# VectorE keeps each row tile in the step of its weighing, and copies the second half of the projections one step later

**Trace summary.** The page is one execution under the profiler, slowest core; times in us unless marked ns, Lnnn a source line. Parts: engine busy times, 40 slices in busy tenths (PEclk is TensorE's granted clock), DMA queues, the critical chain, the costliest instruction groups (busy, mean ns, idle before and its releaser), DMA issues.

```text
span 839.8 us, 22584 instructions
## 1 busy us (share of the span) xinstructions
PE 734.7 (87%) x9486; PEld 471.8 (56%) x9572; DVE 651.5 (78%) x1212; ACT 593.6 (71%) x558; POOL 509.1 (61%) x275
## 2 busy tenths in 40 slices
PE   2568889988988999899989998999899988589898
PEld 2334456555655665566547655665566655566455
DVE  7897888888788888878887879887887877565702
ACT  5876678777876887678767976886788988444310
POOL 1101776678568766866687668667867878833200
PEclk9768999999999999999999999999999999899999
DMA  9997679999987899789979996998899999882002
GB/s 282 389 425 284 174 176 189 197 158 180 197 189 169 163 204 198 157 161 205 203 152 188 192 200 153 179 210 177 167 212 224 210 233 218 189 152 50 1 26 76
DMA packets 332197, 157.59 MB, mean 188 GB/s; under 512 B 308288, under 2 KB 317376, under 8 KB 330048
## 3 DMA queue, kind: packets, MB, share of 16 engines
q1 hardware_dynamic: 332096, 156.14, 85.4%
HBM read 70.65 MB, written 14.16 MB: 101 GB/s over the span
## 4 chain that ended last, share of the span: by engine, by line
PE 59%; DVE 15%; POOL 9%; issue 6%; DMA 5%; ACT 4%; SPq 2%; DVEq 0%; POOLq 0%; ACTq 0%
PE aux_ps L1163 5%; PE aux_ps L1144 5%; POOL work L555 5%; PE aux_ps L1174 5%; DMA work<-work 4%; DVE work L888 4%; PE scores_ps L1247 4%; PE scores_ps L1248 4%; PE aux_ps L1178 4%; PE aux_ps L1316 3%; PE acc_ps L1216 3%; PE acc_ps L1214 3%; PE acc_ps L1215 3%; PE scores_ps L1249 3%; PE acc_ps L1270 2%
## 5 line engine op out<-in xcount | busy, mean ns | idle before, releaser
L555 POOL TENSOR_TENSOR work<-work 128x1024 f16<-128x1024 f32 x128 | 272.0, 2145 | 30.6 <-DMA work<-work 28.9
L592 POOL TENSOR_TENSOR work<-work 128x1024 f16<-128x1024 f32 x64 | 154.4, 2412 | 134.8 <-ACT work L712 134.7
L708 ACT ACTIVATE work<-scores_ps 128x1024 f32<-128x1024 f32 x128 | 130.5, 1020 | 124.3 <-PE scores_ps L1249 113.2
L871 DVE CUSTOM_DVE_ANT_0 aux_ps<-aux_ps,masks 128x1024 f32<-128x1024 f32 x120 | 147.0, 1232 | 53.3 <-PE aux_ps L1163 52.9
L888 DVE CUSTOM_DVE_ANT_0 work<-aux_ps,masks 128x1024 f32<-128x1024 f32 x128 | 156.0, 1219 | 20.5 <-POOL work L555 12.1
L712 ACT ACTIVATE work<-work 128x1024 f16<-128x1024 f32 x128 | 135.3, 1057 | 11.6
L1270 PE MATMUL acc_ps<-values,work 128*128 128x65 f16 x1024 | 122.6, 195 | 14.3 <-DVE head_out L911 7.4
L636 ACT ACTIVATE work<-work,row_shift 128x2048 f32<-128x2048 f32 x64 | 127.2, 1987 | 0.0
L1274 PE MATMUL acc_ps<-values,work 128*128 128x65 f16 x1024 | 122.9, 197 | 0.0
L1272 PE MATMUL acc_ps<-values,work 128*128 128x64 f16 x1024 | 122.3, 194 | 0.0
L1270 PEld LDWEIGHTS acc_ps<-values,work 128*128 128x128 f16 x1024 | 98.4, 100 | 41.4 <-issue 13.6
(11 more groups left out here) (168 smaller groups left out, 1438.1 us busy)
## 6 DMA issues: line engine op xcount, KB each, us to landing
masks<-mask_rows SPq DMA_DIRECT2D x83, 512.0 KB, 4.3
work<-in_adj_dram SPq DMA_DIRECT2D x16, 1024.0 KB, 8.6
mask_rows<-packs SPq DMA_DIRECT2D x8, 512.0 KB, 6.8
mask_rows<-masks SPq DMA_DIRECT2D x8, 512.0 KB, 5.8
heads_kept<-head_out SPq DMA_DIRECT2D x28, 128.0 KB, 4.2
work<-work SPq DMA_TRANSPOSE x192, 4.3
work<-in_x_dram SPq DMA_DIRECT2D x4, 512.0 KB, 5.4
packs<-in_x_dram SPq DMA_DIRECT2D x4, 512.0 KB, 4.5
```

The source lines that it names most:

```text
L555: g_.tensor_tensor(row_lo_sb[:, cols], row_prob(r)[:, cols], row_hi_sb(r)[:, cols], ALU.subtract).then_inc(row_lo, 1)
L592: g_.tensor_tensor(prob_lo(n), prob(s), prob_hi(n), ALU.subtract).then_inc(lo_pool, 1)
L871: v.tensor_tensor_reduce(out=aux_flat(n), in0=aux_flat(n), in1=rows[:, half * HALF:(half + 1) * HALF], scale=1.0, scalar=-3e38, op0=ALU.ad ...
```

**Timings so far.**

- median of 3 runs: 845.22 us (842.62 to 846.93)
- the profiled execution: 841.5 us, span 839.8 us
- mean granted clock of TensorE: 0.961
- PE busy: 734.7 us, 87%
- DVE busy: 651.5 us, 78%
- ACT busy: 593.6 us, 71%
- POOL busy: 509.1 us, 61%
- the chain that ended last: PE 59%, DVE 15%, POOL 9%

**Task.**

```
h = relu(layernorm(x))
adj1 = maximum(adj, eye)
q, k, v = h @ Wqs, h @ Wks, h @ Wvs            # per head, 2048 x 64
scores = q @ k.T / 8 + 0.01 * eye - 1e16 * (1 - adj1)
x = x + sum over heads of softmax(scores) @ v @ Wo
h = relu(layernorm(x))
a_norm = dis[:, None] * adj * dis[None, :]     # dis = (row sums of adj + 1e-8) ** -0.5
x = x + (a_norm @ h) @ W.T + b
```

**Modification.** DVE keeps a weighed row in the odd step of its weighing, behind the drains of that step's first two jobs and the evacuation, and no longer at the start of the next step. In step 1 this is ahead of the copies of the first half of the projections, in step 3 ahead of the drain of the second half. DVE's three copies of the second half move from the end of step 4 to the end of step 5, behind that step's two maxima. POOL's own copies stay in steps 2 and 4.

```
-TO_EXP, TO_HI, TO_LOW, TO_TURN_HI, TO_TURN_LO, TO_WEIGH, TO_KEEP = 1, 2, 3, 3, 4, 7, 8
+TO_EXP, TO_HI, TO_LOW, TO_TURN_HI, TO_TURN_LO, TO_WEIGH, TO_KEEP = 1, 2, 3, 3, 4, 7, 7
...
-            PACK_AT = {1: (0, False), 4: (1, False)}
+            PACK_AT = {1: (0, False), 5: (1, False)}
...
                     jobs = JOBS_AT[n] if s < ST else []
-                    for r in rows_at(n, TO_KEEP):
-                        keep_row(r)
                     for one in jobs[0:1]:
                         drain(*one)
...
                     if s == LAG - 1 and h >= 1:
                         dve.wait_ge(pv_done, h * ST)
                         evacuate(h - 1, NCB - 1)
+                    for r in rows_at(n, TO_KEEP):
+                        keep_row(r)
                     for k in splits_at(s) if last else ():
                         split_heads(k)
```

**Estimate beforehand.** PE was taken to set the pace, in lockstep with DVE through the two aux buffers. The sum was 845.2 - 7.4 - 2 + 12.6 = 848.4 us, predicted as 849 us, with a range from 834 to 859.

**After the run.** The kernel now needs 2.5% more time.

The changed kernel took 865.45 us (863.84 to 867.85, 4 runs) against 844.55 us of the kernel before in the same comparison: a ratio of 1.0248, 95% interval 1.0208 to 1.0289. It is slower by 21 us, above the stated range.

What follows compares the result with a forecast made beforehand.

Steps and rivals of the forecast that it cites:

- The kept row: Step 1: row kept ahead of DVE's copies; PE's 7.4 us of waits nearly vanish, about 2 us more from the last head.
- The collision of the copies with POOL: Step 5, behind the maxima: DVE's three copies meet POOL's two 2.1 us subtractions, taking about 5 us instead of 3.3.
- 0.4 us a head given back by the kept row ahead of the drain in step 3: Step 3: keeping the row ahead of the projections gives DVE 0.4 us back, set against the longer copies.
- PE's wait moves to step 7: PE's 17.5 us of waits for the maxima, about 2.5 us a head, don't go away but move to step 7.
- It grows by some 1.8 us a head: PE's moved wait, put at step 7, gets longer by some 1.8 us a head: 7 x 1.8 = 12.6 us.

**Why the prediction was wrong.**

The prediction said 849 us: a gain of 9.4 us from the kept row, and a loss of 12.6 us from the copies that meet POOL. It had the parts and their signs right and sized the second at less than half: the kept row alone gained 10.4 us, the copies alone lost 27.6 us.

**The main cause.** The three copies of the projections' second half, moved behind the maxima of step 5, meet POOL. The first waits for a copy of POOL, the other two for one of POOL's two subtractions of 2.1 us each, and together they hold back the row drains of step 6. PE stands idle for 4.6 us a head, ahead of its third fill of step 6, the column fill, which turns the column maxima into a row and needs the buffer of the first row half. Its granted clock falls to 0.50 (1.2 GHz) for the matmuls behind. With only the copies moved the kernel took 872.9 us, with only the row kept earlier 835.0 us, against 845.4 us before and 865.5 us with both.

The times of one head's stretch on DVE, worked out from start times in the timelines and averaged over the seven heads, in us. "PE kept busy" is the changed kernel with 120 small matmuls of PE in its wait, "POOL's subtraction behind" the changed kernel in which POOL's subtraction of step 5 starts only after the three copies:

| | before | kept row alone | both, as changed | PE kept busy | POOL's subtraction behind |
|---|---|---|---|---|---|
| the three copies | 3.28 | 3.28 | 5.26 | 5.27 | 1.86 |
| projections' drain (step 3) to first row half (step 6) | 12.98 | 13.14 | 15.08 | 15.09 | 14.07 |
| first to second row half | 2.95 | 3.25 | 2.96 | 2.96 | 2.91 |
| second row half to first maximum (step 7) | 2.08 | 2.15 | 2.35 | 2.09 | 2.35 |
| first to second maximum (step 7) | 2.97 | 2.83 | 4.77 | 3.35 | 4.49 |
| mean granted clock over all of this | 0.94 | 0.90 | 0.83 | 0.97 | 0.85 |

From the kept row alone to the changed kernel the four stretches grow by 1.94 - 0.29 + 0.20 + 1.94 = 3.79 us, times seven 26.5 us. That is most of the 30 us between the medians and of the 34 us between the two profiled executions; the rest lies outside these stretches, and no run explains it. By these rows about half is the delay of the drains, and the 1.94 us of it is what the copies grew by (5.26 - 3.28 = 1.98 us). The other half comes in step 7, behind the wait. In that stretch it goes with the slower clock. How much of it counts in the time of the kernel is not shown: with PE kept busy the clock was about as high as in the kernel before, and the time fell from 865.5 to 860.5 us only.

**The kept row: right.** Predicted were 7.4 us from PE's wait in step 2 and about 2 us from the last head. Alone it gave 10.4 us, and PE's wait for the kept row was gone from the trace.

**The collision of the copies with POOL: right, in mechanism and size.** Predicted were about 5 us for the three instead of 3.3; measured were 5.26 on average and 5.5 in most heads. With POOL's subtraction held back until they were done, two of the three took 0.42 us again and the kernel took 856.2 us instead of 865.5.

**0.4 us a head given back by the kept row ahead of the drain in step 3: wrong.** With the kept row alone the stretch from that drain to step 6 grew from 12.98 to 13.14 us. DVE's own subtraction in step 4, which reads two operands beside POOL, now met POOL's and took 1.71 us instead of 1.22. This fits the same turn-taking; no run isolates it.

**"PE's wait moves to step 7": wrong in its place.** The wait came before that, at the column fill of step 6, because this fill needs the buffer of the first row half. I had followed the maxima and rows through the two buffers and left out the third job of step 6. Between the two places PE has little to do in its order, the column fill and three matmuls of scores, and no run shows that the place by itself cost anything.

**"It grows by some 1.8 us a head": the step that failed.** The 1.8 us are the longer copies (1.7) and DVE's wait for the second maxima (0.5), less the 0.4 us given back. That is what the drains were to start later, and it was nearly right: they started 2.1 us later (15.08 instead of 12.98 us behind the projections' drain). But PE's wait was counted at its own length, as if everything behind it cost what it cost before. TensorE's clock stood at nothing in the sum. From the second row half to the second maximum of step 7 it took 7.12 us a head in the changed kernel instead of 5.05 in the kernel before, another 2.1 us that the prediction had no term for. The granted clock behind the wait was 0.50 in three of the four heads looked at, and 1.00 in the same stretch of a head of the kernel before, and DVE waited for PE there (3.77 us in one head). The trace of the kernel before had the sign of it: in five of seven heads the clock was already down for a while.

How much of the 2.1 us is the clock is shown only in part. With PE kept busy through the wait the stretch between the maxima was 2.77 us in four heads of seven, and the kernel was 5 us (medians) to 13 us (profiled executions) faster. The table gives 1.94 us times seven, 13.6 us, as an estimate of what the stretch between the maxima lost to it, if all of that counts in the time. The Trainium skill, page "TensorE: Matmul & The Clock Gate", section "What's actually happening", has the two levels and that idleness leads to the lower; the trace agrees, with 0.50 behind the idle 4.6 us.

From the kernel before to the changed one the four stretches grow by 4.2 us a head in place of 1.8, which makes the sum 845.2 - 9.4 + 29.3 = 865 us. Counted from the kernel with the kept row alone it is 835.0 + 26.5 = 861.5 us, so that the first comes so close is partly luck.

What stays open: the whole price of the collision, since the edit that removes it also starts POOL's subtraction later, and how the 30 us split between drains and clock. With that subtraction held back and 90 small matmuls of PE in the wait, the clock stayed up in two heads of seven, and the kernel took 856.6 us, no less than with the subtraction held back alone (856.2 us).

**What to carry to other kernels.**

Ahead of moving a short copy on VectorE, look at what GpSimd does in the new place: each copy can wait for one whole instruction there, so three copies of 0.42 us cost 3.3 us beside short instructions and 5.3 us beside long ones. Where a wait of TensorE gets longer, follow every job in the buffer's order to find where it stops, and look in the trace before whether the clock falls behind such waits; if it does, the slower matmuls behind a longer wait are a term of their own. Two edits in one change should be timed apart: here 10 us of gain lay under 28 us of loss.

**What the runs showed of the hardware that wasn't expected.**

- DVE and POOL took turns instruction by instruction: three copies in a row didn't get through in one go, and each waited for one POOL instruction (2.26 and 2.25 us behind subtractions of 2.1 us, 1.17 us behind copies of 1.04 us).
- After a wait of 2.30 us in the kernel with the kept row alone, PE's matmuls of 512 columns took 0.61 to 0.63 us instead of 0.38 in three heads. With POOL's subtraction held back and 90 small matmuls in PE's wait, waits of 0.78 and 1.99 us, 2.9 us apart, ended with slower matmuls too. A wait need not be 4.6 us long to cost the clock. Nor does its length decide it: in another head of each of the two kernels the same waits left the clock at 1.00.
